# Attention in an eight-block kernel: VectorE's side work behind the second row maxima, and row maxima subtracted through an empty query row

### What does this kernel compute?

```python
def _L1_xattn_ref(x, z, Wq, Wkv, Wo):
    ...
    Q = (x @ Wq.T).reshape(B, xN, NUM_HEADS, HEAD_DIM)
    KV = (z @ Wkv.T).reshape(B, zN, 2, NUM_HEADS, HEAD_DIM)
    K = KV[:, :, 0]
    V = KV[:, :, 1]
    attn = jnp.einsum('bqhd,bkhd->bhqk', Q, K) * SCALE
    attn = jax.nn.softmax(attn, axis=-1)
    O = jnp.einsum('bhqk,bkhd->bqhd', attn, V).reshape(B, xN, DIM)
    return O @ Wo.T
```

### What was edited?

On VectorE, for all four attentions, the store of the batch before, the normalisation and the statistics stand after the division that follows the second maxima of a group; `returns.add` stands apart from the statistics, a group ahead of them, and both work one batch further ahead. `flip_low` stands behind the reciprocal. On GpSimd `returns.ask` comes earlier in a batch, and in the unmasked attentions so does the cut of prefetched weights. On ScalarE the third copy of queries and keys in a batch (`make_qk` in m = 2) stands before the second exponential and no longer after it.

For 16-wide heads the row maxima are written to the first empty row of each head. The key copy puts 1.0 in that row (by a bias column), and VectorE subtracts the turned maxima from the queries in place, so that `shift` needs no second set of products and ScalarE no `lower`.

```diff
@@ -268,7 +268,8 @@
         return self.cols[0:rows, at:at + 1]
 
 
-STEPS = {"base": 0, "full": 8, "count": 15, "w_lane": 30, "x_lane": 31, "moved": 32, "edge": 40, "back": 48}
+STEPS = {"base": 0, "full": 8, "count": 15, "w_lane": 30, "x_lane": 31, "moved": 32, "edge": 40, "back": 48,
+         "unit": 56}
 
 
 def attention(kit, tag, heads_d, masked, kv, scale, own, pre, affine=None, ctx_affine=None,
@@ -281,6 +282,8 @@
 
     nc, dram = kit.nc, kit.dram
     d = heads_d
+    spare = d < 32
+    at_top = d if spare else 0
...
@@ -306,7 +309,7 @@
         o_lo = [work.take(f"o_lo{s}", [P, S], F32R) for s in range(2)]
         o_one = [work.take(f"o_one{s}", [P, S]) for s in range(2)]
         top = work.take("top", [P, TB, P])
-        minus_top = work.take("minus_top", [P, S], F32R)
+        minus_top = None if spare else work.take("minus_top", [P, S], F32R)
         stats = work.take("stats", [P, TB, 6])
         mean_var = work.take("mean_var", [P, TB, 2])
         spread = work.take("spread", [P, TB, 1])
@@ -428,8 +431,12 @@
                 if not last:
                     root(b + 1)
                 mask(pool, b, 0, 0)
+                if returns and more and not last:
+                    returns.ask(pool, b + 2)
                 if not first:
                     mend(b, -1)
+                if not masked:
+                    fetch.cut(pool, b)
                 mask(pool, b, 1, 0)
                 mend(b, 0)
                 if not last:
@@ -437,11 +444,10 @@
                     low_q(b + 1)
                 mask(pool, b, 2, 0)
                 mend(b, 1)
-                if returns and more and not last:
-                    returns.ask(pool, b + 2)
                 mask(pool, b, 3, 0)
                 mend(b, 2)
-                fetch.cut(pool, b)
+                if masked:
+                    fetch.cut(pool, b)
 
             if returns:
                 returns.ask(pool, 0)
@@ -492,6 +498,9 @@
                     for n, bias in enumerate((q_bias, k_bias)):
                         last = act.activation(to[:, n, :], ps_front[:, n * S:(n + 1) * S], ACT.Identity,
                                               bias=kit.column(bias, w % groups))
+                elif spare:
+                    last = act.activation(to[:, :, :].rearrange("p n q -> p (n q)"), ps_front[:, :], ACT.Identity,
+                                          bias=kit.step("unit", 1))
                 else:
                     last = act.activation(to[:, :, :].rearrange("p n q -> p (n q)"), ps_front[:, :], ACT.Identity)
                 last.then_inc(qk_made.sem, 1)
@@ -505,6 +514,8 @@
                                    ).then_inc(v_made.sem, 1)
 
             def lower(b, w):
+                if spare:
+                    return
                 act.wait_ge(crowned.sem, crowned.at(b, w + 1))
                 act.wait_ge(shifted.sem, shifted.at(b, 2 * w))
                 act.activation(minus_top[:, :], ps_crown[:, 0:S], ACT.Identity, scale=-1.0).then_inc(lowered.sem, 1)
@@ -527,15 +538,13 @@
                     if m == 2 and not last:
                         flip_out(b + 1)
                     exp(b, m, 0)
-                    if m < 2 or m == 3 and not last:
+                    if m < 2 or not last:
                         make_qk(b, m + 2)
                     exp(b, m, 1)
                     if not (last and m == 3):
                         lower(b, m + 1)
                     if not (first and m == 0):
                         quotient(b, m - 1)
-                    if m == 2 and not last:
-                        make_qk(b, m + 2)
 
             flip_out(0)
             make_qk(0, 0)
@@ -554,9 +563,12 @@
                 for h in range(2):
                     dve.memset(v[h][:, :, :, :], 0.0).then_inc(set_up_v.sem, 1)
 
+            def back(b):
+                if returns:
+                    returns.add(dve, b)
+
             def vary(b):
                 if returns:
-                    returns.add(dve, b)
                     dve.wait_ge(returns.added.sem, returns.added.at(b, TOP * TB))
                     kit.apart(dve)
                 for i in range(TB):
@@ -599,8 +611,16 @@
 
             def tops(b, w, i):
                 dve.wait_ge(scored.sem, scored.at(b, 2 * w + i + 1))
-                dve.tensor_reduce(top[:, i, :].rearrange("p (j r) -> p j r", r=32)[:, :, 0], ps_unit[:, :, 0:S],
+                dve.tensor_reduce(top[:, i, :].rearrange("p (j r) -> p j r", r=32)[:, :, at_top], ps_unit[:, :, 0:S],
                                   AX.X, ALU.max).then_inc(maxed.sem, 1)
+
+            def lower(b, w):
+
+                if not spare:
+                    return
+                q = qk[w % groups][:, 0, :]
+                dve.wait_ge(crowned.sem, crowned.at(b, w + 1))
+                dve.tensor_tensor(q, q, ps_crown[:, 0:S], ALU.subtract).then_inc(lowered.sem, 1)
 
             def invert(b, m):
                 dve.wait_ge(weighed.sem, weighed.at(b, m + 1))
@@ -623,31 +643,36 @@
                         last = dve.tensor_tensor(to[:, b * TB + i, :], to[:, b * TB + i, :], rows[out_bias][:, :], ALU.add)
                     last.then_inc(stored.sem, 1)
 
-            def body(b, first, last):
+            def body(b, first, last, ahead=True):
+
                 for m in range(groups):
-                    if m == 0 and not last:
-                        vary(b + 1)
                     if m < 2:
                         make_v(b, m)
-                    if m == 2:
-                        if not first:
-                            store(b - 1)
-                        if not last:
-                            flip_low(b + 1)
                     more = not (last and m == 3)
                     if more:
                         tops(b, m + 1, 0)
                     if not (first and m == 0):
                         invert(b, m - 1)
+                    if m == 2 and not last:
+                        flip_low(b + 1)
                     if more:
                         tops(b, m + 1, 1)
                     if not (first and m == 0):
                         divide(b, m - 1)
-                    mask(dve, b, m, 1)
                     if m == 0 and not last:
                         norm(b + 1)
+                    if m == 1 and not first:
+                        store(b - 1)
+                    if m == 2 and ahead:
+                        back(b + 2)
+                    if m == 3 and ahead:
+                        vary(b + 2)
+                    mask(dve, b, m, 1)
+                    if more:
+                        lower(b, m + 1)
 
             dve.wait_ge(set_up_v.sem, set_up_v.at(0, set_up_v.per))
+            back(0)
             vary(0)
             norm(0)
             flip_low(0)
@@ -655,10 +680,14 @@
                 dve.wait_ge(rows_in.sem, rows_in.at(0, len(rows)))
             tops(0, 0, 0)
             tops(0, 0, 1)
+            lower(0, 0)
+            back(1)
+            vary(1)
             body(0, True, False)
-            with dve.Fori(1, B - 1) as b:
+            with dve.Fori(1, B - 2) as b:
                 body(b, False, False)
-            body(B - 1, False, True)
+            body(B - 2, False, False, False)
+            body(B - 1, False, True, False)
             invert(B, -1)
             divide(B, -1)
             store(B - 1)
@@ -735,9 +764,9 @@
                 pe.wait_ge(exped.sem, exped.at(b, 2 * m + t))
                 for j in range(4):
                     r = slice(32 * j, 32 * j + 32)
-                    pe.matmul(ps_unit[:, j, S:2 * S], x[r, 1, t * P:(t + 1) * P], x[r, 0, :], start=True, stop=False,
-                              tile_position=(32 * j, 0))
-                for j in range(4):
+                    last = pe.matmul(ps_unit[:, j, S:2 * S], x[r, 1, t * P:(t + 1) * P], x[r, 0, :], start=True,
+                                     stop=spare, tile_position=(32 * j, 0))
+                for j in range(0 if spare else 4):
                     r = slice(32 * j, 32 * j + 32)
                     last = pe.matmul(ps_unit[:, j, S:2 * S], kit.first[r, :], minus_top[r, :], start=False, stop=True,
                                      tile_position=(32 * j, 0))
@@ -3555,14 +3584,15 @@
     cols = {"rb1": "L0_ffn_rb1", "b1": "L0_ffn_b1", "L2_bq": "L2_xattn_bq", "L2_bk": "L2_xattn_bk",
             "L3_bq": "L3_xattn_bq", "L3_bk": "L3_xattn_bk"}
     i.update({n: by_head(i[n]) for n in ("L2_xattn_bq", "L2_xattn_bk")})
+    i["L2_xattn_bk"][C // HEADS::32] = 1.0
     out["cols"] = side(*[i[cols.get(n, "L0_xattn_" + n)].reshape(-1, P).T for n in COLS])
     out["ident"] = np.eye(P, dtype=np.float32)
     e, lane = np.arange(E), np.arange(P)[:, None]
-    steps = np.zeros((P, 56))
+    steps = np.zeros((P, 57))
     for name, at in STEPS.items():
         value = {"base": B * S * e + 1, "full": 2 * P * np.arange(1, E), "count": np.arange(EXTRA), "w_lane": lane - P,
```

(2 more changed lines are left out.)

### What does the profiler show before the change?

One profiled execution on the slowest core, in us unless ns is written; L12 is line 12 of the kernel. 1 busy time (PEld: TensorE's weight loads), 2 busy tenths in 40 slices (PEclk: granted clock), 3 DMA queues, 4 the chain that ended last, 5 costly groups with the idle time before them and its releaser, 6 DMA issues. The chain is left out here.

```text
span 2833.6 us, 53176 instructions
## 1 busy us (share of the span) xinstructions
PE 2330.6 (82%) x20216; PEld 1807.2 (64%) x20224; DVE 1732.5 (61%) x3122; ACT 1095.3 (39%) x1760; POOL 571.7 (20%) x691
## 2 busy tenths in 40 slices
PE   0788889899989978999788888999888888887454
PEld 0656659755558757999755556888655557776332
DVE  6455556556555467877455555776466647765675
ACT  0344335344435344666333333434234331113433
POOL 2233331122211143422123322001022210001100
PEclk9999999899989898999899998999799999998766
DMA  2111110000010124665100000000000000000000
GB/s 80 44 62 67 67 42 16 12 9 8 7 40 9 64 75 143 224 219 208 56 16 30 30 15 11 6 6 8 12 15 14 14 10 3 4 18 29 0 0 30
DMA packets 40462, 121.96 MB, mean 43 GB/s; under 512 B 5801, under 2 KB 20800, under 8 KB 31873
## 3 DMA queue, kind: packets, MB, share of 16 engines
q1 hardware_dynamic: 31728, 76.19, 7.7%
q0 software_dynamic: 8592, 43.85, 4.5%
HBM read 90.91 MB, written 29.10 MB: 42 GB/s over the span
## 5 line engine op out<-in xcount | busy, mean ns | idle before, releaser
L602 DVE TENSOR_REDUCE b_top<-b_ps_unit 128x4 f32<-128x1024 f32 x128 | 156.7, 1224 | 222.4 <-PE b_ps_unit L720 222.4
L602 DVE TENSOR_REDUCE a_top<-a_ps_unit 128x4 f32<-128x1024 f32 x128 | 156.8, 1225 | 191.7 <-PE a_ps_unit L720 191.7
L515 ACT ACTIVATE b_probs<-b_ps_unit 128x1024 f32<-128x1024 f32 x128 | 131.1, 1024 | 367.8 <-PE b_ps_unit L742 367.8
L515 ACT ACTIVATE a_probs<-a_ps_unit 128x1024 f32<-128x1024 f32 x128 | 131.4, 1027 | 312.1 <-PE a_ps_unit L742 312.1
L738 PE MATMUL b_ps_unit<-b_qk 32*128 32x256 f32 x1024 | 94.4, 438 | 63.6 <-DVE b_top L602 46.7
L424 POOL TENSOR_TENSOR b_o_lo<-b_o_one,b_o_hi 128x256 fp32r<-128x256 f32 x64 | 46.7, 729 | 455.6 <-ACT b_o_hi L521 455.6
L738 PE MATMUL a_ps_unit<-a_qk 32*128 32x256 f32 x1024 | 91.9, 428 | 48.7 <-DVE a_top L602 35.0
L608 DVE RECIPROCAL b_o_one<-b_ps_out 128x256 f32<-128x256 f32 x64 | 111.8, 1747 | 11.3 <-PE b_ps_out L776 11.3
L608 DVE RECIPROCAL a_o_one<-a_ps_out 128x256 f32<-128x256 f32 x64 | 111.8, 1747 | 9.1 <-PE a_ps_out L776 7.3
L424 POOL TENSOR_TENSOR a_o_lo<-a_o_one,a_o_hi 128x256 fp32r<-128x256 f32 x64 | 47.8, 746 | 338.6 <-ACT a_o_hi L521 338.6
L129 PE MATMUL experts_ps_h<-experts_x_t_hi,w_hi 128*128 128x256 f32 x368 | 107.8, 293 | 8.9 <-DVE experts_x_t_lo L2037 8.9
(11 more groups left out here) (535 smaller groups left out, 7759.4 us busy)
## 6 DMA issues: line engine op xcount, KB each, us to landing
regions<-a_zero SPq DMA_DIRECT2D x16, 1024.0 KB, 5.2
late_w_raw_up<-w_up SPq DMA_DIRECT2D x7, 1028.0 KB, 6.6
late_w_raw_down<-w_down SPq DMA_DIRECT2D x7, 1024.0 KB, 5.0
results<-experts_y_out SPq DMA_DIRECT2D x23, 256.0 KB, 4.1
x<-x SPq DMA_DIRECT2D x2, 2048.0 KB, 9.0
raw<-w_f SPq DMA_DIRECT2D x32, 128.0 KB, 2.3
raw<-w_tree SPq DMA_DIRECT2D x16, 256.0 KB, 2.9
raw<-w_swiglu SPq DMA_DIRECT2D x16, 240.5 KB, 2.7
```

Of the source, the lines that this page charges most:

```text
L515: act.activation(probs[t][:, :, :], ps_unit[:, :, S:2 * S], ACT.Exp, scale=scale).then_inc(exped.sem, 1)
L602: dve.tensor_reduce(top[:, i, :].rearrange("p (j r) -> p j r", r=32)[:, :, 0], ps_unit[:, :, 0:S], AX.X, ALU.max).then_inc(maxed.sem, 1)
```

### How long did it take before?

| | |
|---|---|
| time, median of 3 runs | 2835.57 us (2828.3 to 2841.01) |
| time of the profiled execution, and its span | 2835.42 us, 2833.6 us |
| busy: TensorE / VectorE / ScalarE / GpSimd | 82% / 61% / 39% / 20% |
| granted TensorE clock, whole span | 0.926 |
| in `a1`, 95 to 370 us / in `a2`, 590 to 840 us | 0.99 / 0.99 |
| in `b1`, 1410 to 1560 us / 1560 to 1710 us | 0.92 / 0.93 |
| around and in `b2`, 1990 to 2150 us / 2150 to 2310 us | 0.91 / 0.99 |

### What was predicted before the run?

Bound: the four attentions' cycle handed round by TensorE, VectorE and ScalarE. Terms 18, 14, 24 and 15 us sum to 71; less 5 for filling gaps, plus 7 for the clock, giving 2762 us, range 2720 to 2800.

### Did it help?

The edit saved 3.6% of the run time.

The changed kernel takes 2734.84 us (median of 4 runs, 2723.39 to 2738.27) against 2836.51 us in the same comparison: a ratio of 0.9638, 95% interval 0.9602 to 0.9674. It is 102 us faster; 74 us had been forecast.

A forecast was written before the change was run, and what follows sets the result against it.

The forecast's parts named there:

- the clock: First attention's granted clock of 0.92 to 0.93 should rise when the 3.39 us hole closes; 7 us added to the gain.
- Returned rows: First 16-wide attention: adds and statistics before the first group's first maxima cost 3.0 us in 7 batches, 21 us; 18 kept.
- Low part of the queries: Before first maxima in two attentions: wait 1.34 us instead of 0.35, 1.0 us for 7 batches each, 14 us.
- Copy of queries and keys ahead of the exponential: Copy made before exponentials: 32-wide attentions lose 12.9 us, 16-wide ones 0.82 us a batch, 14 times; together 24 us.
- Products with the maxima: In the attentions, these products end 0.12 us behind those they follow; 128 times, 15 us.
- fuller gaps: VectorE's new subtraction, about 0.4 us, falls into a nearly 3 us gap after second maxima; 5 us taken off.
- The way to a slower kernel: Subtraction delays next first maxima 0.8 us in 128 groups, clock falls, 71 us eaten: 2860 us; slower by over 0.5%: 0.02.
- the masked attention, where the forecast saw the copy alone: For the 32-wide attentions the forecast named only the query and key copy, 12.9 us.

### Why the prediction came out right, and where its steps missed

The forecast was 2762 us, from 2720 to 2800; 2734.84 us were measured. The direction and the place were right: the waits in front of the first row maxima, and in front of the scores, were the path. The gain was 102 us where 74 had been forecast. Two misses, both to the same side, make 21 of these 28 us: the mask (13.7 us) and the clock (7.6 us). The rest is not taken apart; the second 16-wide attention alone differed by 5 us between two executions of the same code. That the time is inside the range is owed to the range's width, since the mask was no term of the sum.

**The main cause is that side work which itself has to wait no longer stands ahead of the row maxima on VectorE, nor the copy of queries and keys behind the second exponential on ScalarE.** The largest part is the returned rows in the first 16-wide attention, 33.0 of the 102 us. With only these changed, the kernel took 2800.61 instead of 2831.98 us, and that attention 279.4 instead of 312.4 us. Requested at the head of a batch, the rows are there when VectorE comes to add them; this early request alone, with the adds left where they were, brought 28.9 of the 33.0 us.

- *Returned rows, forecast 18 us, and the clock, forecast 7 us.* The wait came out as forecast: the interval from second to next first maxima fell from 7.49 to 4.43 us, six times, 18.4 us. That the size fits is partly luck: the forecast counted seven batches, one too many, and took off 3 us for adds that would not fit, while all of them fitted. The clock was sized at half of what it was: 14.6 us. In each of six batches TensorE stood idle for 3.35 to 3.39 us; within 1.4 us of the end of each of these waits its clock fell to half of full speed (1.2 instead of 2.4 GHz), and products that otherwise take 0.28 us took 0.42. The granted clock over the attention, behind its first 23 us, went from 0.94 to 1.00 once these waits were gone. Such a wait costs its own length and then the slow products behind it.
- *Low part of the queries, forecast 14 us.* Put back alone, it cost 12.4 us in the two 16-wide attentions: 0.74 us in each of 14 batches, where 1.0 had been forecast, and some 2 us of slow groups. Right in mechanism and nearly in size.
- *Copy of queries and keys ahead of the exponential, forecast 24 us.* Alone it gained 7.1, 6.2 and 7.9 us in three attentions, but lost 5.3 us in the fourth, and the kernel as a whole went from 2831.98 to only 2825.11 us. There the group that it shortens is the one that hides the transfer of the returned rows: VectorE's wait for them grew from 1.61 to 2.50 us, and TensorE's from 3.39 to 5.37. The terms are not independent, as the sum took them to be: in that attention the copy pays only with the early request. No run has just these two together; in the changed kernel with the products put back, the interval at the copy's place is 4.19 us, and 5.08 with the returned rows alone changed.
- *Products with the maxima, forecast 15 us, less 5 us for fuller gaps.* Put back, they lengthened the two attentions by 9.4 us: 0.02 to 0.13 us a half. The net of 10 us was right by the traces; the times with and without them, 2739.13 and 2734.84 us, scatter too much to show it alone. The way to a slower kernel that the forecast named, a subtraction that delays the next first maxima by 0.8 us in 128 groups while the clock falls, did not come: there are 64 such groups, behind the start of the attentions no interval got shorter without the subtraction, and with it the clock stayed at 1.00 behind the start of the first 16-wide attention.
- *The step that failed: the masked attention, where the forecast saw the copy alone.* It became 20.8 us faster, and the copy alone gives 7.1; 13.7 us were not foreseen. They come from the place of the mask. VectorE takes its work in order, the mask waits for the second exponential, and normalisation, store and statistics stood behind it. With the mask put back in front, that attention took 304.4 instead of 287.2 us and the kernel 2752.55 (some of these 17.2 us are scatter of the clock). From before to changed, the gaps with that side work got 20.2 us shorter, and one other interval 6.5 us longer, mostly because ScalarE's copies of turned rows now hold up the exponential there. The trace before had the mask to read (L381 is the mask, L564 the statistics, L602 the maxima); the diff had it in the moved call:

```profile
297.75 0.69 DVE L381 TENSOR_TENSOR a_kept<-a_probs,all_tri 128x512 f32<-128x512 f32 x1 [2.69 <-ACT a_probs L515]
298.36 0.75 DVE L564 BATCH_NORM_STATS2 a_stats<-x 128x6 f32 x2
...
299.65 1.23 DVE L602 TENSOR_REDUCE a_top<-a_ps_unit 128x4 f32<-128x1024 f32 x1
```

The diff moves more lines than it moves work. Store, normalisation and statistics stood between the second maxima and the next first ones before, too; in VectorE's order they only changed places with the mask, and what left its gap are the adds and the low part of the queries. The unmasked 32-wide attention, which has neither, gained 6.1 us, and the copy alone gave it 6.2.

The Trainium skill ("TensorE: Matmul & The Clock Gate", Architectural detail) says that the queues of ScalarE and VectorE are strictly first in, first out. The trace agrees: with the mask in front, the ready statistics stood 2.69 us behind it.

What is not settled: which few groups of the 16-wide attentions, most of them at the start, run with the clock down. It changes from execution to execution: the second of these attentions took 283.2 and 288.2 us in two runs in which its code was the same. The earlier cut of weights on GpSimd was not run alone.

### What carries over to other kernels?

In an engine's program order, put work that is ready ahead of work that has to wait, and put both behind the operation that another engine is waiting for; a wait in the middle of a queue delays all that follows. Ask for a transfer by the time it takes, not by where its data are used: a step that gets shorter uncovers it, so fix the transfer first and then shorten the step. After such a move look at the other engines' orders again: here the masked attention now loses 1 us a batch to copies ahead of an exponential on ScalarE. When pricing a hole in TensorE's work, count the slow products behind it too.

### What did the runs show of the hardware that had not been expected?

- A wait of TensorE of 3.39 us per batch, 3.0 us more than an undisturbed one of 0.35, cost 2.4 us a batch on top in slow products: the granted clock over the attention was 0.94 with it, 0.99 where it was 1.03 us, and 1.00 where it was gone, while waits of 1.33 us elsewhere in the batch stayed.
- Four adds of 128 x 256 on VectorE took 1.9 us while GpSimd was idle and 4.0 us while it took low parts and cast weights.
- The fetch of one batch's returned rows, in four requests from GpSimd, took 6.84 and 6.85 us from the first request to the first add, in two kernels in which VectorE waited for it.
